# Attention stage: the first batch's keys on one DMA queue, the first group's queries on another, all other loads behind them, and the values copied after the first maxima

### What does this kernel compute?

```python
def _L1_xattn_ref(q, k, v):                 # q: [4, 512, 512], k and v: the same context [4, 512, 128]
    B, S, E = q.shape
    H, KV = (NUM_Q_HEADS, NUM_KV_HEADS)     # 32, 8
    D = E // H                              # 16
    G = H // KV                             # 4
    scale = math.sqrt(D)
    qh = q.reshape(B, S, KV, G, D).transpose(0, 2, 3, 1, 4)
    kh = k.reshape(B, S, KV, D).transpose(0, 2, 1, 3)
    vh = v.reshape(B, S, KV, D).transpose(0, 2, 1, 3)
    scores = jnp.einsum('bkgsd,bktd->bkgst', qh, kh) / scale
    weights = jax.nn.softmax(scores, axis=-1)
    out = jnp.einsum('bkgst,bktd->bkgsd', weights, vh)
    return out.transpose(0, 3, 1, 2, 4).reshape(B, S, E)

x = x + _L1_xattn_ref(_layernorm(x, axis=-1), ctx_512, ctx_512)
```

### What does the change do?

SyncE's queue takes the keys of batch 0 and their rows of ones first, then the queries of group 1; it waits until the keys have landed, and then takes the queries of groups 2 and 3 and the old tokens. The queries of group 0 move to the head of ScalarE's queue. ScalarE waits for them and for the keys of batch 0 before it issues the context and the keys of batches 1 to 3. VectorE copies the values out of the context behind the 32 maxima of groups 0 and 1, no longer ahead of them, and GpSimd waits for that copy behind the split of group 0's maxima, with one more step of its counter.

```diff
                 def load_x(G, k):
                     sp.dma_start(x_old[k % RING][:, :, :], group_tokens(G)).then_inc(x_loaded[k % RING], 16)
 
-                load_q(0, 0)
                 for r, j in enumerate(K_PART):
                     sp.dma_start(kT[r * HD:(r + 1) * HD, 0:KV, :], k_parts[j, 0, :, :].rearrange("(h d) t -> d h t", d=HD)).then_inc(k_in[0], 16)
                 sp.wait_ge(consts, 4)
                 sp.dma_start(kT[PAIR_ROWS:ROWS_ALL, 0:KV, :], bass.AP(one_rows, 0, [[N, PARTS], [0, KV], [1, N]])).then_inc(k_in[0], 16)
-                for k in range(1, QR):
+                load_q(1, 1)
+                sp.wait_ge(k_in[0], 16 * (len(K_PART) + 1))
+                for k in range(2, QR):
                     load_q(k, k)
                 for G in range(RING):
                     load_x(G, G)
...
+                for r, j in enumerate(Q_PART):
+                    act.dma_start(qT[0][r * HD:(r + 1) * HD, :, :],
+                                  q_parts[j, 0, 0:GD, :].rearrange("(h d) s -> d h s", d=HD)).then_inc(q_in[0], 16)
+                act.wait_ge(k_in[0], 16 * (len(K_PART) + 1))
+                act.wait_ge(q_in[0], 16 * len(Q_PART))
                 act.dma_start(ctx_sb[:, :, :], ctx_dram.rearrange("b (t p) f -> p (b t) f", p=P)).then_inc(ctx_in, 16)
                 act.wait_ge(consts, 4)
                 for b in range(1, B):
...
             @block.vector
             def _(dve):
                 V = nc.vector
-                dve.wait_ge(ctx_in, 16)
-                for b in range(B):
-                    last = V.tensor_copy(val_all[:, b * KV:(b + 1) * KV, :, :].rearrange("p g t d -> p t g d"),
-                                         ctx_sb[:, b * NT:(b + 1) * NT, :].rearrange("p t (g d) -> p t g d", d=HD))
-                last.then_inc(val_all_ready, 1)
-
                 def maximum(G, k, n):
...
                 for G in range(LEAD):
                     for n in range(MAXES):
                         maximum(G, G, n)
+                dve.wait_ge(ctx_in, 16)
+                for b in range(B):
+                    last = V.tensor_copy(val_all[:, b * KV:(b + 1) * KV, :, :].rearrange("p g t d -> p t g d"),
+                                         ctx_sb[:, b * NT:(b + 1) * NT, :].rearrange("p t (g d) -> p t g d", d=HD))
+                last.then_inc(val_all_ready, 1)
...
-                pool.wait_ge(val_all_ready, 1)
                 LINKS = 4
...
                 split_maxima(0, 0)
+                pool.wait_ge(val_all_ready, 1)
+                pool.sem_inc(turns, 1)
                 take_values(0, 0)
```

### Where does the old version spend its time?

The page is one execution under the profiler, slowest core; times in us unless marked ns, Lnnn a source line. Parts: engine busy times, 40 slices in busy tenths (PEclk is TensorE's granted clock), DMA queues, the critical chain, the costliest instruction groups (busy, mean ns, idle before and its releaser), DMA issues. The chain is left out here.

```text
span 2298.7 us, 33608 instructions
## 1 busy us (share of the span) xinstructions
PE 1841.5 (80%) x8271; PEld 904.8 (39%) x8272; DVE 1461.6 (64%) x3126; ACT 1051.0 (46%) x1893; POOL 881.0 (38%) x949
## 2 busy tenths in 40 slices
PE   5588766887547999999982298888889429999994
PEld 2243333434344555555542022222222414444442
DVE  5777766777585565565555377777775575555552
ACT  5577766777333332233223156666667422222221
POOL 5465665666303555555542111111111013444441
PEclk8799987999778999999995589999999759999997
DMA  4100211110254789878556911111111626998884
GB/s 138 51 38 38 64 66 56 38 38 29 92 186 113 174 185 235 211 185 209 113 87 184 169 35 52 52 51 50 50 50 33 218 86 179 227 229 230 231 210 110
DMA packets 202160, 275.34 MB, mean 120 GB/s; under 512 B 83500, under 2 KB 121868, under 8 KB 200972
## 3 DMA queue, kind: packets, MB, share of 16 engines
q1 hardware_dynamic: 156955, 171.18, 24.4%
q0 software_dynamic: 38544, 97.02, 20.9%
q10 hardware_dynamic: 6561, 5.98, 1.4%
HBM read 204.44 MB, written 73.37 MB: 121 GB/s over the span
## 5 line engine op out<-in xcount | busy, mean ns | idle before, releaser
L1891 DVE TENSOR_REDUCE a_negmax<-a_m 128x1 f32<-128x512 f32 x512 | 328.1, 686 | 102.8 <-PE a_m L1747 101.2
L283 POOL TENSOR_TENSOR g_near<-g_mask,g_tb 128x512 f32<-128x512 f32 x256 | 322.5, 1275 | 155.6 <-DVE g_emin L544 153.6
L1839 ACT ACTIVATE a_prob<-a_s 128x1024 f32<-128x1024 f32 x256 | 260.6, 1021 | 142.6 <-PE a_s L1758 134.5
L365 PE MATMUL g_pt<-g_ident,g_p 128*128 128x128 f32 x1024 | 186.0, 314 | 130.3 <-DVE g_pT L553 121.2
L1283 PE MATMUL f_gu_bank<-f_wgu,f_xT 128*128 x768 | 267.9, 492 | 6.8 <-issue 3.6
L1747 PE MATMUL a_m<-a_kT,a_qT 112*128 (+1 forms) x512 | 198.3, 398 | 83.4 <-DVE a_negmax L1891 39.0
L474 ACT ACTIVATE g_p<-g_e,g_emin 128x512 f32<-128x512 f32 x256 | 183.3, 716 | 121.9 <-DVE g_emin L544 119.9
L1249 POOL DMA_INDIRECT tokens<-f_y,f_ids x96 | 151.1, 1573 | 220.2 <-DMA tokens<-f_y,f_ids 173.5
L1283 PE MATMUL s_gu_bank<-s_wgu,s_xT 128*128 128x512 f32 x512 | 232.5, 597 | 2.3 <-ACT s_xT L1335 1.6
L365 PEld LDWEIGHTS g_pt<-g_ident,g_p 128*128 128x128 f32 x1024 | 127.5, 157 | 257.9 <-DVE g_pT L553 205.2
L544 DVE CUSTOM_DVE_ANT_0 g_e<-g_near,g_h 128x512 f32<-128x512 f32 x256 | 173.3, 677 | 60.6 <-ACT g_h L459 31.7
(11 more groups left out here) (295 smaller groups left out, 2807.3 us busy)
## 6 DMA issues: line engine op xcount, KB each, us to landing
s_wgu<-in_L_ffn_w_gate_up SPq DMA_DIRECT2D x32, 1024.0 KB
f_wgu<-in_L_ffn_gate_up_proj SPq DMA_DIRECT2D x32, 768.0 KB
s_wd<-in_L_ffn_w_down SPq DMA_DIRECT2D x32, 512.0 KB, 4.1
a_qT<-q_parts SPq DMA_DIRECT2D x224, 64.0 KB, 2.2
g_tb<-neighbours SPq DMA_DIRECT2D x8, 1536.0 KB, 7.7
f_wd<-in_L_ffn_down_proj SPq DMA_DIRECT2D x32, 384.0 KB, 5.4
q_parts<-p_part SPq DMA_DIRECT2D x48, 128.0 KB, 2.3
g_tb<-neighbours SPq DMA_DIRECT2D x8, 512.0 KB, 4.3
```

The costliest lines, as they stand in the source:

```text
L283: pool.tensor_tensor(near[:, n % LAG, :], mask[slot][:, local % NT, :], t_all[k % SLOTS][:, local // NT, :], ALU.add).then_inc(near_ready, 1)
L365: last = nc.tensor.transpose(pt_bank[n % PT_BANKS][:, c, :], prob[:, n % LAG, c * P:(c + 1) * P], ident[:, :])
L1839: nc.scalar.activation(prob[n % QR][:, :, :], s_bank[n % RING][:, :, :], ACT.Exp).then_inc(p_ready, 1)
L1891: V.tensor_reduce(negmax[k % RING][:, st, head:head + 1], m_bank[n % RING][:, :], X_AXIS, ALU.max, negate=True).then_inc(m_read, 1)
```

### What were the times without the change?

| what | value |
| --- | --- |
| time, median of 3 runs | 2304.65 us (2304.18 to 2306.5) |
| time of the profiled execution | 2300.46 us |
| its span | 2298.7 us |
| busy share of the span | PE 80%, DVE 64%, ACT 46%, POOL 38% |
| reductions to maxima (line 1891) | 328.1 us, 686 ns each |
| exponentials (line 1839) | 260.6 us, 1021 ns each |
| products for the maxima (line 1747) | 198.3 us, 398 ns each |

### What was predicted before the run?

The prediction took TensorE's 25 us wait for batch 0's keys, amid all other loads, as the bound at the stage's opening. Terms -13 + 5 = -8 us gave likeliest 2296.5 us, range 2291 to 2301.

### What happened to the run time?

New time over old: 0.9957, so close to no change.

| what | before | after |
| --- | --- | --- |
| time, median of 7 runs each | 2306.77 us (2304.18 to 2311.26) | 2297.28 us (2292.93 to 2302.16) |
| ratio | | 0.9957, 95% interval 0.9943 to 0.9971 |
| profiled execution's span | 2298.7 us | 2291.1 us |

What follows compares the result with a forecast made beforehand.

Steps and rivals of the forecast that it cites:

- -13 us at the first product: Attention stage's opening: with only the needed loads in flight, TensorE's first product runs near 1292 instead of 1305.4, 13 us earlier.
- +5 us given back: Between first product and first scores: the moved value copies and ScalarE's late copy of the maxima together cost 5 us.
- 2 us to the first packet: Attention stage's opening: about 2 us pass before the first packet of the needed loads moves.
- 1.4 MB at 145 GB/s: Loads ahead of the first product: about 1.4 MB remain and pass in 9.5 us at 145 GB/s.
- two thirds of the bytes: Wait before the first product, old kernel: two thirds of the bytes moved belong to the context and later batches' keys.
- The copies of the values: VectorE, between maxima of groups 0 and 1 and those of group 2: four copies, 1.43 us each, about 5.7 us.
- ScalarE's late copy of the maxima: ScalarE issues its 25 loads only from 1292 on, so it copies the first maxima some 5 us late, mostly overlapped.
- The way to a slower kernel: First maxima's small transfers queue behind the bulk until rows land after 1331, copies on top: about 2310 us; slower chance 0.04.
- The rest of the stage keeps its length: Remaining attention stage: paced group by group, unchanged in length; later keys have over 40 us until group 3 needs them.

### Why the prediction came out right in its sum, and which terms were mis-sized

**The main cause.** In the kernel before, TensorE's first product waited 24.95 us from the opening of the attention stage for the keys of the first batch, which shared the DMA engines with the context, with keys that are needed far later and with the queries of later groups. With those held back it came at 13.80 us, and the stage shrank from 509.49 to 500.21 us; the kernel went from 2306.77 to 2297.28 us, a ratio of 0.9957 (0.9943 to 0.9971). That the holding back is the cause, two kernels show that differ in nothing else (both with the old order of the loads on SyncE's queue, the copies of the values moved, and bounds asserted on three loaded values of an earlier layer): with all loads issued at once the first product came at 23.39 us and the stage took 508.1 us, with the holds 12.86 and 500.5 us. The forecast was 2296.5 us, by -13 us at the first product and +5 us given back; it stood on a median of 2304.65 us for the kernel before, which over seven runs was 2306.77 us, so the forecast time is closer than the forecast gain (8 us against 9.5 us).

**The first product, 13 us earlier by the forecast, 11.15 us measured.** The mechanism was right, the size was not. I took 2 us to the first packet, which no row of the kernel before showed, and 1.4 MB at 145 GB/s, 11.5 us in all. In a kernel with exactly these loads in flight the first bytes moved 0.9 us after the opening (1311.6 to 1312.5), the 1.4 MB took some 10.5 us at about 130 GB/s, and another 1.5 to 2 us went by from the last bytes (1323.0 to 1323.7) to the product at 1325.2. I had left out that last piece, the time until landed data release the engine that waits, and had taken the rate from a stretch in which other loads were mixed in. I had also given two thirds of the bytes of the wait to the context and the later keys; ScalarE's queue, which carried them, moved 2.42 of the 4.16 MB (58%), and it takes the later groups' queries on SyncE's queue to come to the two thirds that the first product did not need.

**Holding back is what gains, not the two queues.** With the first queries and the keys all on SyncE's queue, and the rest still held, the first product came at 12.86 us and the stage took 500.5 us, against 13.65 and 501.4 us with two queues. With the new order on two queues and no holds the first product came at 16.52 us, so the order alone brings most of the gain there. ScalarE then issued the first of the later keys only 13.5 us after the opening. But the stage still took 506.9 us, as the traffic of these loads ended late (45.2 us after the opening, against 39.7 us) and the first scores waited for it. The Trainium skill says, in "DMA: Bandwidth & Descriptors", section "Issuing engines are not separate DMA queues", that loads started by different engines end up on the same 16 DMA engines and interleave there, and that a second issuing engine saves only issue time. The traces agree: one queue for the 14 loads was not slower, 12.86 against 13.65 us.

**The copies of the values, counted with 1.43 us each and 5.7 us in all; measured 1.42 us for all four.** I misread the row: in a timeline line with x4 the duration is that of the four together. They run from 1324.00 us, beside the first scores at 1324.47, and hold up next to nothing: the first maximum of the third group follows the first scores by 1.57 us (1.60 before). Moved alone they gained nothing that can be told: the stage took 508.1 us, against 509.5 before. But they had to move: left ahead of the first maximum, with the loads held back, they made VectorE wait for the context, its first maximum came 23.1 us after the opening (14.3 otherwise), and the stage took 507.2 us. So what the move is worth depends on the other half of the change: close to nothing alone, 5.8 us beside the held loads.

**What was given back, forecast 5 us, measured 1.9 us.** Of this 1.33 us lie between the first product and the first scores and 0.54 us behind them. The 0.54 us are within what that piece varies by (459.2 to 460.1 us); TensorE's granted clock stayed at 0.50 until 4.4 us behind the first scores (2.6 us before), ahead of which TensorE had been idle for 1.11 us, and the fifth pair of score products came 6.77 us behind the first (6.33 us before). No run shows that the clock costs this.

I named two causes, the copies and ScalarE's late copy of the maxima, some 5 us late. ScalarE did stand in its issues, and copied the maxima 16.9 us after the first product (14.8 before), 2.1 us late. What the scores waited for is the next link, for 1.11 of the 1.33 us: the three small loads that bring the maxima's rows into the query tile. In every run in which the scores waited for them, they came 1.8 to 2.4 us after the end of the bulk, that is, of the traffic of context, keys, queries and old tokens (the last half microsecond with the DMA engines 80% busy). The bulk ended 38.5 us and the scores came 40.47 us after the opening with the change, 39.7 and 41.81 with the change and bounds asserted on three loaded values, as in all kernels that follow, 38.5 and 40.43 with one queue, 43.9 and 45.69 with the second group's queries held back too, 45.2 and 47.57 with the holds left out. Before, the bulk ended at 39.0 us and the scores ran at 50.29, paced by the maxima. So the change brought the first scores forward to where the end of the bulk lets them run.

The rows did not wait behind loads of their own queue at that time: with the bounds they had all been issued in SyncE's queue by 1345.5 us, and from 1346 to 1350.5 us not one packet of that queue moved while ScalarE's queue moved 953; then SyncE's queue moved 24 small packets and the scores followed. The Trainium skill states, in "DMA: Bandwidth & Descriptors", section "Queues, rings and completion order", that each DMA engine takes turns between its queues packet by packet, and that one load is split across up to 16 of them. In those 4.5 us the trace shows no such turns; whether a turn is longer than these packets or the rows were held at another place, no run shows.

**The way to a slower kernel was the right one to fear.** I had put it as the maxima's rows stuck behind the bulk until after the old time of the exponentials. It happened in small: 1.11 us of wait with the change, 5.49 us with the holds left out, 6.51 us with the second group's queries held back too. In none of them did the scores come later than in the kernel before: 47.57 us after the opening at the latest, against 50.29 us.

**"The rest of the stage keeps its length" held.** From the first scores to the next stage's opening it took 459.20 us before and 459.74 us after, and 459.2 to 460.1 us in every run.

The sum came out near by luck, because two errors in part cancel: 1.85 us too much at the first product and 3.1 us too much given back.

### What carries over to other kernels?

Where a stage opens on a wait for loads, list what the first instruction needs, issue that, and hold the rest until it has landed; the gain is the others' share of the DMA time, and a second queue adds nothing by itself. Leave a little of the next-needed data in the queue behind it: holding everything left the DMA engines nearly idle for about 3 us, and the stage was 4.3 us longer, though one execution does not show that all of this is the hole's. Then look at the end of the bulk, since the first small load that the chain needs (here 4 KB rows of maxima) may land only then, and in a timeline read a duration beside xN as that of all N.

### What did the runs show of the hardware that was not expected?

- Loads of 64 and 128 KB in rows of 1 KB kept the 16 DMA engines 90% busy or more in the mean and moved only about 130 GB/s with nothing else in flight. When the context passed, with other queries beside it, the same engines moved 279 to 377 GB/s (1300 to 1303 us of the kernel after). What in the pattern of the keys' and queries' loads costs this was not tried.
- Three loads of 4 KB, issued into saturated queues, took from 1349.6 to about 1362 us in the run without holds; the median from issue to landing over all loads of that query tile was 2.2 us. With the holds and bounds, the same three loads were issued from 1343.6 to 1345.5 us and no packet of their queue moved from 1346 to 1350.5 us, while the other queue moved 953.
- The bulk of 6.9 MB took 34.9 us in one kernel (the copies alone moved), 39.0 us in the kernel before with the same loads, and 45.2 us with the holds left out, with the engines near fully busy in each. What sets this rate was not found.
- The asserted bounds on three loaded values cost 27 us in the expert layer of 96 tiles (623.6 us against 596.4 us). In the attention stage the first product came within 0.2 us of the kernel without them (13.65 us against 13.80 us).
